# Four loads of four diagonals each, in place of sixteen, between a block's dot products and its first dense layer

## What was changed

`pairs` is laid out as (quad of samples, plane, sample of the quad) with partition = 32 x band + n, where band is diagonal // 4 and plane is diagonal % 4, so that four neighbouring diagonals of one n are contiguous both in `spread` and in `pairs`. A load carries one band: 31 partitions, 8 quads (4 for a half), 128 contiguous floats, where a load carried one diagonal: 32 partitions, 8 quads, 32 floats. There are 4 loads for a block instead of 16, two from each issuing queue. The dense features no longer pass through `spread`: a fifth load writes them from their own input to partitions 31, 63, 95 and 127. The dots of a half are stored with one DMA of 128 partitions instead of four of 32 (two and two from two queues for the last half, now one and one). In the last block, layer 3 of the block before is moved ahead of the last turn, the first quarter of layer 1 of the first half is moved between the dots of the second half, and layer 1 of the second half waits for all loads at once and goes column block by column block rather than plane by plane. The rows of W_top1 are permuted to match.

```diff
-DOTS = FEATS * ROW
-QUAD = DOTS + DENSE * QT
-SLABS = DENSE
-PLANES = SLABS * FEATS // P
+DIAGONALS = DENSE
+BANDS = 4
+PLANES = DIAGONALS // BANDS
+LOADS = BANDS + 1
...
-        pairs = sb("pairs", [P, PLANES, BS])
+        pairs = sb("pairs", [P, BLOCK_TILES * QUADS, PLANES, QT])
...
-        spread = nc.dram_tensor("spread", (BLOCKS * BLOCK_TILES * QUADS, QUAD), F32).ap()
+        spread = nc.dram_tensor("spread", (BLOCKS * BLOCK_TILES * P, ROW), F32).ap()
...
-        def store_dots(queue, k, h, quads):
+        def store_dots(queue, k, h, s0, s1):
 
             queue.wait_ge(moved_act, half_no(k, h) + 1)
             queue.wait_ge(moved_dve, half_no(k, h) + 1)
-            for s in quads:
-                at = half_no(k, h) * QUADS + s
-                queue.dma_start(spread[at:at + 1, 0:DOTS].rearrange("o (n x) -> (o n) x", n=FEATS),
-                                dots_sb[32 * s:32 * s + 32, :, :].rearrange("p m t -> p (m t)")
-                                ).then_inc(dots_stored, DMA)
-
-        def load_slabs(queue, k, h0, halves, slabs, loaded):
-
-            for d in slabs:
-                rows = 32 * (d % 4)
-                src = bass.AP(tensor=spread.tensor, offset=half_no(k, h0) * QUADS * QUAD + (d + 1) * QT,
-                              ap=[[ROW + QT, FEATS], [QUAD, halves * QUADS], [1, QT]])
-                queue.dma_start(pairs[rows:rows + 32, d // 4, h0 * P:(h0 + halves) * P].rearrange(
-                    "p (q t) -> p q t", t=QT), src).then_inc(loaded[d // 4], DMA)
+            at = half_no(k, h) * P
+            queue.dma_start(spread[at + 32 * s0:at + 32 * s1, :],
+                            dots_sb[32 * s0:32 * s1, :, :].rearrange("p m t -> p (m t)")).then_inc(dots_stored, DMA)
+
+        def load_dense(queue, k):
+
+            queue.dma_start(pairs_flat[FEATS - 1:P:FEATS, :], dense[BANDS * k:BANDS * (k + 1), :]
+                            ).then_inc(pairs_loaded, DMA)
+
+        def load_pairs(queue, k, h0, halves, bands, loaded):
+
+            for d in bands:
+                src = bass.AP(tensor=spread.tensor, offset=half_no(k, h0) * P * ROW + (PLANES * d + 1) * QT,
+                              ap=[[ROW + QT, FEATS - 1], [FEATS * ROW, halves * QUADS], [1, PLANES * QT]])
+                queue.dma_start(pairs[FEATS * d:FEATS * d + FEATS - 1, h0 * QUADS:(h0 + halves) * QUADS, :, :].rearrange(
+                    "p q r t -> p q (r t)"), src).then_inc(loaded, DMA)
 
...
-            sp.dma_start(spread[:, DOTS:QUAD], dense).then_inc(dense_spread, DMA)
             sp.wait_ge(lookup_stored, DMA)
             load_rows(1, 0)
             sp.wait_ge(low_done, NL)
             for dst, src in ((w1_sb, w1), (w2_sb, w2), (w3_sb[:], w3), (b1_sb[:], b1), (b2_sb[:], b2)):
                 sp.dma_start(dst, src).then_inc(weights_loaded, DMA)
-            sp.wait_ge(dense_spread, DMA)
 
             for k in range(BLOCKS):
                 if k > 0:
-                    store_dots(sp, k - 1, 1, range(QUADS))
-                    sp.wait_ge(dots_stored, half_no(k, 0) * QUADS * DMA)
+                    store_dots(sp, k - 1, 1, 0, QUADS)
                     if k > 1:
 
                         sp.wait_ge(layer_out, (C1 + C2) * (k - 2) + C1)
-                    load_slabs(sp, k - 1, 0, 2, range(0, SLABS, 2), PLANES * [pairs_loaded])
+                    load_dense(sp, k - 1)
+                    sp.wait_ge(dots_stored, half_no(k, 0) * DMA)
+                    load_pairs(sp, k - 1, 0, 2, (0, 1), pairs_loaded)
                 if k < LAST:
                     if k > 0:
                         load_rows(k + 1, 0)
                     load_rows(k + 1, 1)
-                store_dots(sp, k, 0, range(QUADS))
-            sp.wait_ge(dots_stored, (half_no(LAST, 0) + 1) * QUADS * DMA)
+                store_dots(sp, k, 0, 0, QUADS)
             sp.wait_ge(layer_out, (C1 + C2) * (LAST - 1) + C1)
-            load_slabs(sp, LAST, 0, 1, range(SLABS), PLANES * [pairs_loaded])
-            store_dots(sp, LAST, 1, (0, 1))
-            sp.wait_ge(dots_stored, BLOCKS * BLOCK_TILES * QUADS * DMA)
-            load_slabs(sp, LAST, 1, 1, range(0, SLABS, 2), last_loaded)
+            load_dense(sp, LAST)
+            sp.wait_ge(dots_stored, (half_no(LAST, 0) + 1) * DMA)
+            load_pairs(sp, LAST, 0, 1, range(BANDS), pairs_loaded)
+            store_dots(sp, LAST, 1, 0, QUADS // 2)
+            sp.wait_ge(dots_stored, (half_no(LAST, 1) + 2) * DMA)
+            load_pairs(sp, LAST, 1, 1, (0, 1), last_loaded)
 
...
+                else:
+                    relu_first(0)
                 move_dots(k, 1)
-            for c in range(C1):
-                dve.wait_ge(layer_out, (C1 + C2) * LAST + (c + 1))
-                relu(hidden[c % 2][:, HALVES[0]], h1T[:, c, HALVES[0]], b1_sb[:, c:c + 1], relu_done)
+            for c in range(1, C1):
+                relu_first(c)
             for c in range(C2):
...
-                        load_slabs(act, k - 1, 0, 2, range(1, SLABS, 2), PLANES * [pairs_loaded])
+                        load_pairs(act, k - 1, 0, 2, (2, 3), pairs_loaded)
...
-            store_dots(act, LAST, 1, (2, 3))
-            act.wait_ge(dots_stored, BLOCKS * BLOCK_TILES * QUADS * DMA)
-            load_slabs(act, LAST, 1, 1, range(1, SLABS, 2), last_loaded)
+            store_dots(act, LAST, 1, QUADS // 2, QUADS)
+            act.wait_ge(dots_stored, (half_no(LAST, 1) + 2) * DMA)
+            load_pairs(act, LAST, 1, 1, (2, 3), last_loaded)
...
+            def operand(r, quads):
+                return pairs[:, quads, r, :]
+
+            def layer1(rnd, c, cols=slice(0, BS), quads=slice(0, BLOCK_TILES * QUADS)):
 
                 pe.wait_ge(relu_done, (C1 + C2) * rnd + (c + 1))
                 for r in range(PLANES):
                     inst = nc.tensor.matmul(hidden[c % 2][:, cols], w1_sb[:, r, c * P:(c + 1) * P],
-                                            pairs[:, r, cols], start=(r == 0), stop=(r == PLANES - 1))
+                                            operand(r, quads), start=(r == 0), stop=(r == PLANES - 1))
                 inst.then_inc(layer_out, 1)
 
             def layer2(rnd, c, cols=slice(0, BS)):
...
             turn(LAST, 1, 3)
             layer2(LAST - 1, 1)
+            layer3(LAST - 1, range(2))
             turn(LAST, 1, 4)
             dot(LAST, 1, 0)
             dot(LAST, 1, 1)
-            layer3(LAST - 1, range(2))
+            pe.wait_ge(pairs_loaded, LOADS * DMA * BLOCKS)
+            pe.wait_ge(y_moved, BLOCKS)
+            layer1(LAST, 0, HALVES[0], slice(0, QUADS))
             dot(LAST, 1, 2)
             dot(LAST, 1, 3)
-            pe.wait_ge(pairs_loaded, SLABS * DMA * BLOCKS)
-            pe.wait_ge(y_moved, BLOCKS)
-            for c in range(C1):
-                layer1(LAST, c, HALVES[0])
+            for c in range(1, C1):
+                layer1(LAST, c, HALVES[0], slice(0, QUADS))
             for c in range(C2):
                 layer2(LAST, c, HALVES[0])
 
-            for r in range(PLANES):
-                pe.wait_ge(last_loaded[r], 4 * DMA)
-                for c in range(C1):
-                    inst = nc.tensor.matmul(last1[c], w1_sb[:, r, c * P:(c + 1) * P], pairs[:, r, HALVES[1]],
-                                            start=(r == 0), stop=(r == PLANES - 1))
-                    if r == PLANES - 1:
-                        inst.then_inc(last1_out, 1)
-                if r == 0:
+            pe.wait_ge(last_loaded, BANDS * DMA)
+            for c in range(C1):
+                for r in range(PLANES):
+                    inst = nc.tensor.matmul(last1[c], w1_sb[:, r, c * P:(c + 1) * P],
+                                            operand(r, slice(QUADS, 2 * QUADS)), start=(r == 0), stop=(r == PLANES - 1))
+                inst.then_inc(last1_out, 1)
+                if c == 0:
                     pe.wait_ge(relu_dve, C2)
-                    for c in range(C2):
-                        inst = nc.tensor.matmul(y_ps[:, 0:1], h2T[:, c, HALVES[0]], w3_sb[:, c:c + 1],
-                                                start=(c == 0), stop=(c == C2 - 1))
+                    for r in range(C2):
+                        inst = nc.tensor.matmul(y_ps[:, 0:1], h2T[:, r, HALVES[0]], w3_sb[:, r:r + 1],
+                                                start=(r == 0), stop=(r == C2 - 1))
                     inst.then_inc(y_out, 1)
...
-            rows[32 * (d % 4) + n, d // 4] = row
+            rows[FEATS * (d // PLANES) + n, d % PLANES] = row
...
-            np.asarray(inputs["dense_ctx"]).reshape(QUADS, QT, BLOCKS, BLOCK_TILES, DENSE).transpose(2, 3, 0, 4, 1)
-        ).reshape(BLOCKS * BLOCK_TILES * QUADS, DENSE * QT),
+            np.asarray(inputs["dense_ctx"]).reshape(QUADS, QT, BLOCKS, BLOCK_TILES, BANDS, PLANES).transpose(2, 4, 3, 0, 5, 1)
+        ).reshape(BLOCKS * BANDS, BLOCK_TILES * QUADS * PLANES * QT),
```

(31 more changed lines are left out.)

## The computation

```python
e = jnp.stack([tbl_0[ids[:, 0]], ..., tbl_31[ids[:, 31]]], axis=1)   # (2048, 32, 128)
dot = jnp.einsum('bnd,bmd->bnm', e, e)
iu, ju = jnp.triu_indices(32, k=1)
z = dot[:, iu, ju]                                                    # (2048, 496)
h = jnp.concatenate([z, dense_ctx], axis=1)                           # (2048, 512)
h = jnp.maximum(h @ W_top1 + b_top1, 0.0)                             # 512
h = jnp.maximum(h @ W_top2 + b_top2, 0.0)                             # 256
y = h @ W_top3                                                        # (2048, 1)
```

## The kernel as it stood

| | before |
|---|---|
| median of 3 runs | 445.03 us (442.33 to 445.4) |
| profiled execution, its own time | 439.37 us |
| span of the profiled execution | 437.6 us |
| mean granted clock of TensorE | 0.992 |
| busy: TensorE, VectorE, ScalarE, GpSimd | 92%, 64%, 28%, 71% |
| chain that ended last, by engine | PE 59%, DVE 20%, POOL 11%, DMA 3% |
| mean DMA rate over the span | 110 GB/s |

### Profiler output for the unedited kernel

One profiled execution on the slowest core, in us unless ns is written; L12 is line 12 of the kernel. 1 busy time (PEld: TensorE's weight loads), 2 busy tenths in 40 slices (PEclk: granted clock), 3 DMA queues, 4 the chain that ended last, 5 costly groups with the idle time before them and its releaser, 6 DMA issues.

```text
span 437.6 us, 15302 instructions
## 1 busy us (share of the span) xinstructions
PE 400.6 (92%) x6556; PEld 363.8 (83%) x6556; DVE 279.3 (64%) x857; ACT 124.6 (28%) x256; POOL 310.0 (71%) x324
## 2 busy tenths in 40 slices
PE   2788788999999999999999999999999999999677
PEld 1687788888988889898998899888998889888477
DVE  3997576992289753993479842994569932980021
ACT  3635221222322322232332232223322233123201
POOL 4888777777777777777777777777777777777500
PEclk9998999999999999999999999999999999999989
DMA  8987632742336331551327332462317332352421
GB/s 207 245 203 192 231 103 54 150 128 66 92 99 141 91 98 52 129 149 49 102 70 169 85 102 54 109 161 54 103 53 175 96 91 64 97 104 57 103 67 23
DMA packets 54163, 48.34 MB, mean 110 GB/s; under 512 B 42888, under 2 KB 43208, under 8 KB 54000
## 3 DMA queue, kind: packets, MB, share of 16 engines
q1 hardware_dynamic: 26728, 24.48, 21.2%
q0 software_dynamic: 10240, 20.99, 18.5%
q10 hardware_dynamic: 17160, 2.42, 3.5%
HBM read 39.40 MB, written 8.58 MB: 110 GB/s over the span
## 4 chain that ended last, share of the span: by engine, by line
PE 59%; DVE 20%; POOL 11%; issue 4%; DMA 3%; SPq 2%; ACTq 1%; ACT 0%
PE looked L588 23%; DVE onehot L362 18%; PE hidden L627 13%; POOL gathered L300 11%; PE dots L617 10%; PE trans L601 5%; PE hidden L634 5%; SPq L231 2%; PE hidden L642 1%; DVE dots_sb L370 1%; ACTq L231 1%; DMA gathered<-tbl,rows_all 1%; DMA counts_sb<-row_counts 1%; DMA spread<-dots_sb 1%; PE looked L745 1%
## 5 line engine op out<-in xcount | busy, mean ns | idle before, releaser
L300 POOL DMA_INDIRECT gathered<-tbl,rows_all x320 | 309.8, 968 | 101.9 <-issue 95.1
L588 PE MATMUL looked<-onehot,high 125*128 125x256 f32 x816 | 210.7, 296 | 15.8 <-DVE onehot L362 6.6
L362 DVE TENSOR_SCALAR_CACHE_REDUCE onehot<-row_sb 125x512 fp32r<-125x512 f16 (+1 forms) x364 | 219.6, 671 | 0.5
L588 PE MATMUL looked<-onehot,low 125*128 125x256 f32 x816 | 201.8, 285 | 0.0
L588 PEld LDWEIGHTS looked<-onehot,high 125*128 125x128 f32 x816 | 157.9, 193 | 24.8 <-DVE onehot L362 12.6
L588 PEld LDWEIGHTS looked<-onehot,low 125*128 125x128 f32 x816 | 158.3, 194 | 0.0
L472 ACT COPY embT<-looked 128x256 f32<-128x256 f32 x96 | 33.0, 394 | 140.9 <-PE looked L588 136.6
L464 ACT COPY embT<-trans 128x512 f32<-128x512 f32 x80 | 47.2, 590 | 68.1 <-PE trans L601 43.1
L617 PEld LDWEIGHTS dots<-embT 128*32 128x32 f32 x4096 | 45.7, 110 | 18.1 <-issue 11.1
L627 PE MATMUL hidden<-pairs,place 128*128 128x256 f32 (+1 forms) x256 | 59.0, 377 | 0.7 <-DMA pairs<-spread 0.7
L370 DVE COPY dots_sb<-dots 128x512 f32<-128x512 f32 x16 | 11.1, 692 | 74.0 <-PE dots L617 74.0
(11 more groups left out here) (47 smaller groups left out, 89.0 us busy)
## 6 DMA issues: line engine op xcount, KB each, us to landing
spread<-dots_sb SPq DMA_DIRECT2D x62, 128.0 KB
row_sb<-lookup_rows SPq DMA_DIRECT2D x14, 384.0 KB, 4.1
gathered<-tbl,rows_all POOLq DMA_INDIRECT x320
place<-tbl SPq DMA_DIRECT2D x9, 448.0 KB
pairs<-spread SPq DMA_DIRECT2D x56, 32.0 KB
pairs<-spread ACTq DMA_DIRECT2D x56, 32.0 KB
place<-tbl SPq DMA_DIRECT2D x3, 560.0 KB
place<-w SPq DMA_DIRECT2D x1, 1024.0 KB
```

The lines of the kernel that those rows point to most:

```text
L300: nc.gpsimd.indirect_dma_start(out=gathered[:, n % SLOTS, j, :], out_offset=None, in_=tables[f], in_offset=bass.IndirectOffsetOnAxis(ap=ro ...
L362: inst = nc.vector.tensor_scalar(ones, rows, float(c), None, ALU.is_equal, ALU.add, accum_out=marks[0:RP, mark:mark + 1])
L588: inst = nc.tensor.matmul(looked[i % BANKS][:, j - 2 * i, :], part[0:RP, cols], onehot[0:RP, place, j - 2 * i, :], start=(c == 0 and j == ...
```

## A guess before measuring

The prediction took TensorE and GpSimd's gathers to bound the kernel before, and slow 31-row loads to stall the changed one: 154 + 12 + 14 - 1 = 179 us on 445 us, 624 rounded to 620 us, between 510 and 680.

## Measured

New time over old: 1.385, so slower.

The changed kernel takes 614.16 us (median of 6 runs, 612.49 to 615.67); the kernel before takes 443.9 us beside it (442.33 to 445.4). The ratio is 1.385, with a 95% interval from 1.381 to 1.390. The profiled execution's span is 610.7 us, 173.1 us over that of before. The ratios in this document are worked out from undisturbed runs alone, which leaves out three of the 19 runs of the kernel before in the experiments, and they can differ by a few tenths of a per cent from the quotient of the medians.

What follows compares the result with a forecast made beforehand.

Steps and rivals of the forecast that it cites:

- The round trip lies off the path before.: Round trip of a block's dots through DRAM: slack of 11 us, so removing issues or small packets there gains nothing.
- 31 rows aren't shared, and one engine carries all four loads.: New `pairs` loads: 31 rows aren't shared by the 16 DMA engines; one engine carries a block's four loads.
- 31 us for four loads, layer 1 about 33 us after the issue.: A block's loads: at 16.2 GB/s on one engine, 7.8 us each, 31 us for four, landing about 33 us after issue.
- TensorE stands for 22 us in each of 7 blocks, 154 us in all, and the gathers can't win it back.: Layer 1: TensorE waits 22 us in each of 7 blocks, 154 us; gathers, held by full slots, can't recover it.
- At the end 12 us more for the first half's loads, 14 for the second half's, and 1 back for fewer stores.: Last block: first half's loads hold TensorE 12 us, second half's 14 us more; fewer stores give 1 us back.

## Review

### Why the prediction was right

The main cause of the loss is the number of rows in a load. Each new load has 31 rows in place of 32, and 31 rows ran on a single DMA engine, the same for all four loads of a block: from the first issue to layer 1 passed 32.6 us in place of 11.7, and each block came to cost about 21.4 us more. With each load sent as 30 rows and 1 row, and nothing else altered, the changed kernel took 442.3 us, as the kernel before; cut as 29 and 2 it took 614.0 us; cut as 31 and 1 in the kernel before, which has none of the new layout, it took 717.6 us (the last two are single runs).

- *The round trip lies off the path before.* That held. The second block's loads were issued at 132.05 us, their last packets ran at 139.6, and layer 1 came to them at 143.74 without a wait, so fewer issues and larger packets could gain nothing in the loop. The changed kernel with 32-row loads, which has both and no slow load, took 439.3 us against 443.4, a ratio of 0.9955 [0.9913, 0.9997], barely clear of 1.
- *31 rows aren't shared, and one engine carries all four loads.* No time of the kernel before bore on it; its code hinted at it, as it cuts its 125-row tables into 112 and 13. The runs show it now: while the changed kernel's last four loads were alone in flight, the DMA engines moved 19 to 22 GB/s and were busy for 6.6% of sixteen, and one queue alone went as fast as two (46 packets in 1.2 us at the end, 273 in 7 us before it, both 20 GB/s). The Trainium skill's page "DMA: Bandwidth & Descriptors", section "Why a DMA increments its semaphore by 16 and not by 1", says that a DMA runs on the largest number of engines up to 16 that divides the slowest dimension (of those larger than 1) of both sides, and, when SyncE or ScalarE issues it, on the lowest-numbered ones. All four runs agree with the first part: 32 and 30 rows were fast, 31 and 29, two primes above 16, slow. Of the second part the trace shows that the loads shared one engine, not which one. The four counts don't tell this rule from a plainer one, that odd counts aren't shared: an odd count with a divisor up to 16, such as 25 rows, wasn't tried.
- *31 us for four loads, layer 1 about 33 us after the issue.* Measured were 32.6 us in the second block. The rate behind it was taken from the gather queue, 16.2 GB/s on an engine. An engine with nothing else to do moved about 20 GB/s, at which a block's 0.51 MB would take some 26 us (an estimate); in the loop it also carries its part of the gathers and of the row loads, which the sum left out. That the two nearly cancel is luck.
- *TensorE stands for 22 us in each of 7 blocks, 154 us in all, and the gathers can't win it back.* Layer 1 of the first block came 21.3 us late (114.3 for 93.0) and that of the seventh 149.8 us late (543.75 for 394.00), 21.4 us a block. Of a block's loss, 20.9 us are the longer way from issue to layer 1 (32.6 us from 154.10 to 186.69, for 11.7), and the first eight matmuls behind the wait add 1.9 (3.78 us for 1.89), at a granted clock of 0.50, that is 1.2 GHz; 1.4 us came back elsewhere in the block. The clock wasn't in the sum, so the nearness of 21.4 to 22 is in part luck too. Nor did TensorE stand for the loads alone: in the second block it waited 10.6 us for them and 7.3 us for ScalarE's copies, which were held behind an issue. The gathers didn't win it back: GpSimd stood 147.9 us for TensorE to free its slots.
- *At the end 12 us more for the first half's loads, 14 for the second half's, and 1 back for fewer stores.* The sum came near, 25 predicted and 23.3 measured (the span's 173.1 less 149.8), but its split was off, so this is luck as well. The first half's loads held TensorE for 5.55 us and not for 12: TensorE reached them about 9 us after their issue and not 5.5, with a granted clock of 0.51 from 566 to 571 us, and from issue to layer 1 were 14.7 us (561.5 to 576.2) and not 17. The stores gave 0.5 us back and not 1 (3.7 us from their issue to that of the loads, for 4.2). Counted from the seventh block's layer 1, the last loads' issue came 9.7 us later than before, the loads took 11.6 us longer (14.8 for 3.2), and the work behind them 2.0 us longer (11.2 for 9.2), at a granted clock of 0.54 in its first 5 us.

In all, 179 us were expected to be lost, for a forecast of 620 us; 170.3 us were lost, and 614.2 us were measured. The mechanism was right; the nearness of the number owes something to errors that cancelled.

### What to carry to other kernels

Before a DMA's shape is changed for larger packets or fewer issues, look at its row count on both sides: 32 to 31 rows cost this kernel 38% of its time, and sending the odd row apart, so that 30 rows can be shared, gave it all back. A slow load of this kind shows in the trace as low DMA use together with a long wait for a DMA, and as a flat rate, here 20 GB/s, however many loads are in flight. Saving issues and packets on a round trip that TensorE didn't wait for was worth next to nothing; lengthening it by 21 us was paid in every block, because the 11.7 us before held only some 4 us to spare.

### What the runs showed of the hardware

- Behind a load on one engine, the next issue can be held, and with it the engine that issues. In the second block ScalarE's first 31-row load went out in 0.2 us and its second took 11.5 us; with each load cut as 29 and 2 rows the three longest issues in the chain took 10.1, 1.1 and 13.7 us, where an issue had a median of 0.47 us before. ScalarE's copies waited for them. The chain of waits can then blame the issuing engine and not the load.
- One engine moved 19 to 22 GB/s in packets of 512 bytes. With the loads of the kernel before cut as 31 and 1 rows, in packets of 128 bytes, the flat rate was mostly 14 to 15 GB/s, about 9 ns a packet. The busy time of a packet is no safe price for it: in the kernel before's last loads, shared by the engines, it was 12.2 ns (29.4% of sixteen engines over 6 us, 2,304 packets), and the price of 12 ns put the landing of the 31-row loads 9 us too late.
- Row loads of `row_sb`, in 128 rows, landed after a median of 10.4 us in place of 4.1. That their part on the slow engine queues behind the `pairs` loads is a likely reason, which no run isolates. VectorE waited 100.8 us for them in all.
- With four 32-row loads a block, a wait of 1.56 us ahead of the last half's layer 1 went with a granted clock of 0.72 behind it, where the kernel before ran the same matmuls without a wait ahead of them at 1.00. A load that lands earlier isn't yet an earlier end.
